# Causal attention: later keys zeroed by GpSimd on the exponentials, mask of the scores added by TensorE, one plain maximum for two heads

### What is the reference?

```python
q_in = _apply_rope(xh, sin, cos).reshape(B, S, E)
q = (q_in @ Wq.T + bq).reshape(B, S, H, D)      # B = 8, S = 512, H = 16, D = 16
k = (q_in @ Wk.T + bk).reshape(B, S, H, D)
v = (x @ Wv.T + bv).reshape(B, S, H, D)
scores = jnp.einsum('bqhd,bkhd->bhqk', q, k) * scale
causal = jnp.tril(jnp.ones((S, S), dtype=bool))
scores = jnp.where(causal[None, None], scores, -jnp.inf)
attn = jax.nn.softmax(scores, axis=-1)
ctx = jnp.einsum('bhqk,bkhd->bqhd', attn, v).reshape(B, S, E)
x1 = _layer_norm(x + ctx @ out_proj_w.T + out_proj_b, ln1_w, ln1_b)
```

### Which lines change?

The later keys are no longer masked in the transposed scores. ScalarE takes the exponential of all that it reads, and GpSimd then sets the entries of later keys to zero in the 128x128 blocks on the diagonal, two heads at once (`zero_later_keys`); the values wait for it. The small matmuls that add -BIG now follow the plain scores, with a mask of the other orientation, so VectorE takes one plain maximum over both heads, as in stage A. GpSimd's queue in stage D is put in a new order (`causal_group`): the layer norm's weight and bias, and the two halves of the rotation, are separate pieces between the selects. `scale_output` and `shift_output` are the two halves of `apply_weights`.

```diff
--- before.py
+++ after.py
@@ -135,8 +135,7 @@
         k.zone(*zones["turn"])
         r1, r2, r3 = (k.sb(n, [P, TB, D // 2]) for n in ("r1", "r2", "r3"))
         k.zone(*zones["masks"])
-        mask_s = k.sb("mask_s", [P, S])
-        identh, mask_k = (k.sb(n, [P, 2, P], BF16) for n in ("identh", "mask_k"))
+        identh, mask_q = (k.sb(n, [P, 2, P], BF16) for n in ("identh", "mask_q"))
         k.zone(*zones["work"])
         w = {n: k.sb(f"w{n}", [P, KC, D]) for n in "qk"}
         x_t = k.sb("x_t", [P, KC, S])
...
@@ -226,7 +225,7 @@
         task_steps = {"q1": (0, 1, 2), "k1": (0, 3, 4), "V0": (1, 1, 2), "V1": (1, 3, 4), "xT0": (2, 1), "xT1": (2, 2),
                       "q0": (3, 1, 2), "k0": (3, 3, 4)}
         AHEAD = {"q0": 2, "k0": 2, "q1": 1, "k1": 1, "V0": 1, "V1": 1, "xT0": 2, "xT1": 2}
-    NAV, LAST_UNIT = TB, max(unit_at.values())
+    NAV, LAST_UNIT, UNITS = TB, max(unit_at.values()), len(unit_at)
     COUNT = {n: len(at) - 1 for n, at in task_steps.items()}
     COUNT.update({"m": 1, "OT": 1, "bo": 1})
     task_at = {}
@@ -369,8 +368,8 @@
             for n in "qk":
                 sp.dma_start(w[n][:], ins["w" + n].rearrange("(c p) n -> p c n", p=P)).then_inc(w_in, 16)
                 sp.dma_start(bias[n][:], ins["b" + n]).then_inc(w_in, 16)
-            sp.wait_ge(mask_made, 8)
-            for m in (identh, mask_k):
+            sp.wait_ge(mask_made, 6)
+            for m in (identh, mask_q):
                 sp.dma_start(m[HALF:P], m[0:HALF]).then_inc(mask_in, 16)
             yield "tables"
         else:
@@ -424,13 +423,19 @@
                 pe.wait_ge(stack_in[g // 2], 128 * (b + 1))
             if layer1 and i == 0:
                 pe.wait_ge(*ahead["misc_free"])
+                pe.wait_ge(mask_in, 32)
             elif layer1 and i <= STEPS:
                 pe.wait_ge(max_done, i)
             elif i >= 2:
                 pe.wait_ge(max_done, i - 1)
             for e in range(2):
                 made = pe.matmul(s_ps[:, buffer(i), e, 0:n], QS[b % 2][rows(e, KS_ROWS), NPAIR * g + pr, t * P:(t + 1) * P],
-                                 KS[b % 2][rows(e, KS_ROWS), NPAIR * g + pr, 0:n], start=True, stop=True)
+                                 KS[b % 2][rows(e, KS_ROWS), NPAIR * g + pr, 0:n], start=True, stop=not layer1)
+            if layer1:
+                for c in range(2):
+                    for e in range(2):
+                        made = pe.matmul(s_ps[:, buffer(i), e, t * P + HALF * c:n], identh[rows(e, HALF), c, :], mask_q[rows(e, HALF), c, HALF * c:P],
+                                         start=False, stop=c == 1)
             made.then_inc(s_ready, 1)
 
         def scores_t(G, u):
@@ -442,23 +447,19 @@
             for kc, at, n in part:
                 for e in range(2):
                     made = pe.matmul(out[e][:, at:at + n], KS[b % 2][rows(e, KT_ROWS), NPAIR * g + pr, kc * P:(kc + 1) * P],
-                                     QS[b % 2][rows(e, KT_ROWS), NPAIR * g + pr, S - n:S], start=kc == part[0][0], stop=not layer1,
+                                     QS[b % 2][rows(e, KT_ROWS), NPAIR * g + pr, S - n:S], start=kc == part[0][0], stop=kc == part[-1][0],
                                      skip_group_check=True)
-                    if not layer1:
+                    if kc == part[-1][0]:
                         made.then_inc(ring_ready, 1)
-                if layer1:
-                    for c in range(2):
-                        for e in range(2):
-                            made = pe.matmul(out[e][:, at:at + HALF * (c + 1)], identh[rows(e, HALF), c, :], mask_k[rows(e, HALF), c, 0:HALF * (c + 1)],
-                                             start=False, stop=c == 1, skip_group_check=True)
-                            if c == 1 and kc == part[-1][0]:
-                                made.then_inc(ring_ready, 1)
 
         def values(G, i):
             b, g = divmod(G, NG)
             kc = av_order[i]
             j, at, n = place[kc]
-            taken(pe, ("st", G, last_unit[kc], 1))
+            if layer1:
+                pe.wait_ge(zeroed, UNITS * G + last_unit[kc] + 1)
+            else:
+                taken(pe, ("st", G, last_unit[kc], 1))
             if i == 0 and G:
                 pe.wait_ge(ot_copied, G)
             if i == 0 and g == 0:
@@ -572,7 +573,6 @@
                 pe.wait_ge(*ahead["pt_free"])
                 pe.wait_ge(*ahead["x_ready"](NB - 1))
                 pe.wait_ge(w_in, 96)
-                pe.wait_ge(mask_in, 32)
             scores(1, u)
             if layer1:
                 for task in MID.get(u, ()):
@@ -637,14 +637,7 @@
             i = STEPS * G + u
             n = P * (t + 1) if layer1 else S
             dve.wait_ge(s_ready, i + 1)
-            if layer1:
-                for e in range(2):
-                    at = STEPS * e + u
-                    made = dve.tensor_tensor_reduce(s_ps[:, buffer(i), e, 0:n], s_ps[:, buffer(i), e, 0:n], mask_s[:, S - n:S], -1.0, BIG, ALU.add, ALU.min,
-                                                    nm[:, G % 2, at:at + 1])
-                made.then_inc(max_done, 1)
-                return
-            dve.tensor_reduce(nm[:, G % 2, :].rearrange("p (e u) -> p e u", e=2)[:, :, u], s_ps[:, i % 2, :, 0:n],
+            dve.tensor_reduce(nm[:, G % 2, :].rearrange("p (e u) -> p e u", e=2)[:, :, u], s_ps[:, buffer(i), :, 0:n],
                               axis=AX.X, op=ALU.max, negate=True).then_inc(max_done, 1)
 
         def split_m(G):
@@ -713,7 +706,6 @@
                 dve.wait_ge(tables_in, 32)
                 rotate_odd(b)
                 yield "rope", b
-            dve.wait_ge(mask_made, 8)
             for u in range(STEPS):
                 maxima(0, u)
                 if u < STEPS - 1:
...
@@ -928,16 +922,59 @@
             pool.memset(KS[par][:].bitcast(F32), 1.0).then_inc(ones_set, 1)
 
         def set_masks():
-            for m in (identh, mask_k, mask_s):
+            for m in (identh, mask_q):
                 pool.memset(m[:], 0.0).then_inc(mask_made, 1)
-            pool.wait_ge(mask_made, 3)
-            pool.affine_select(out=mask_s[:, S - P:S], in_=mask_s[:, S - P:S], compare_op=ALU.is_ge, fill=-BIG, base=0,
-                               pattern=[[-1, P]], channel_multiplier=1).then_inc(mask_made, 1)
+            pool.wait_ge(mask_made, 2)
             for c in range(2):
                 pool.affine_select(out=identh[:, c, :], in_=identh[:, c, :], compare_op=ALU.not_equal, fill=1.0, base=HALF * c,
                                    pattern=[[-1, P]], channel_multiplier=1).then_inc(mask_made, 1)
-                pool.affine_select(out=mask_k[:, c, :], in_=mask_k[:, c, :], compare_op=ALU.is_ge, fill=-BIG, base=-HALF * c,
-                                   pattern=[[1, P]], channel_multiplier=-1).then_inc(mask_made, 1)
+                pool.affine_select(out=mask_q[:, c, :], in_=mask_q[:, c, :], compare_op=ALU.is_ge, fill=-BIG, base=HALF * c,
+                                   pattern=[[-1, P]], channel_multiplier=1).then_inc(mask_made, 1)
+
+        def zero_later_keys(G, u):
+
+            part, _ = unit(u)
+            taken(pool, ("st", G, u, 1))
+            for kc, at, n in part:
+                block = PT[:, 2 * u:2 * u + 2, at:at + P]
+                made = pool.affine_select(out=block, in_=block, compare_op=ALU.is_ge, fill=0.0, base=0, pattern=[[0, 2], [1, P]], channel_multiplier=-1)
+            made.then_inc(zeroed, 1)
+
+        def causal_group(G, b, g):
+            rotated = g == 0 and b + 2 < NB
+            if g == 0 and b and b + 1 < NB:
+                split("k", b + 1, 0)
+            if g == 1 and b + 1 < NB:
+                split("k", b + 1, 1)
+            if rotated:
+                rstd_of(b + 2)
+            if G + 1 < GROUPS:
+                bounce_out(G + 1)
+            zero_later_keys(G, 0)
+            zero_later_keys(G, 1)
+            if g == 0 and b + 1 < NB:
+                split("q", b + 1, 1)
+            if g == 3 and b:
+                second_stage(b - 1)
+            if g == 3 and b + 2 < NB:
+                split("q", b + 2, 0)
+            if G + 1 < GROUPS:
+                bounce_in(G + 1)
+            zero_later_keys(G, 2)
+            if rotated:
+                rotate_even(b + 2)
+            if g == 1 and b + 1 < NB:
+                add_bo(b + 1)
+            zero_later_keys(G, 3)
+            zero_later_keys(G, 4)
+            if rotated:
+                rotate_odd(b + 2)
+            if g == 3 and b:
+                scale_output(b - 1)
+            zero_later_keys(G, 5)
+            if g == 3 and b:
+                shift_output(b - 1)
+            yield G, STEPS - 1
 
         if layer1:
             set_masks()
@@ -981,38 +1018,31 @@
             bounce_in(0)
         for G in range(GROUPS):
             b, g = divmod(G, NG)
+            if layer1:
+                yield from causal_group(G, b, g)
+                continue
             if g == 0 and b and b + 1 < NB:
```

(25 more changed lines are left out.)

### What does the profiler show before the change?

How to read it: one execution, slowest core, us unless ns; L and a number is a source line. 1 busy time by engine, 2 the same in 40 slices (tenths; PEclk the granted TensorE clock), 3 DMA queues, 4 the chain that set the end, 5 groups by cost and what they waited for, 6 DMA issues and landing times.

```text
span 1985.3 us, 31507 instructions
## 1 busy us (share of the span) xinstructions
PE 1773.5 (89%) x10372; PEld 1106.1 (56%) x10372; DVE 1303.5 (66%) x3520; ACT 838.6 (42%) x1713; POOL 751.5 (38%) x960
## 2 busy tenths in 40 slices
PE   3899999998899999999888887889888898899996
PEld 2233333333358888888777674444444444477785
DVE  2677777776735555556667676666766667567775
ACT  1366666676742222222333432445554544522221
POOL 2222233322223334334432323435543632146666
PEclk8699999998789999999998998898998998899998
DMA  6533554435110000000011172344324423020000
GB/s 150 126 71 91 118 130 118 93 85 120 45 36 1 0 0 0 0 1 17 11 57 52 44 137 67 83 98 95 77 61 97 109 71 90 3 84 27 19 19 25
DMA packets 91343, 125.46 MB, mean 63 GB/s; under 512 B 13736, under 2 KB 45888, under 8 KB 91200
## 3 DMA queue, kind: packets, MB, share of 16 engines
q1 hardware_dynamic: 85056, 121.54, 26.0%
q0 software_dynamic: 6144, 2.12, 0.6%
HBM read 80.55 MB, written 42.99 MB: 62 GB/s over the span
## 4 chain that ended last, share of the span: by engine, by line
PE 65%; DVE 14%; DMA 7%; issue 5%; ACT 4%; POOL 3%; SPq 1%; DVEq 0%; POOLq 0%; ACTq 0%
PE banks L111 31%; PE banks L468 8%; PE banks L432 6%; PE banks L444 6%; PE banks L502 5%; PE banks L511 4%; DVE banks L643 4%; DMA A_QS<-A_scratch_m 3%; ACT A_PT L809 2%; DMA A_scratch_m<-A_MT 2%; PE banks L487 1%; PE banks L452 1%; DVE banks L1866 1%; DVE C_nmax L1868 1%; DMA A_KS<-A_scratch_k 1%
## 5 line engine op out<-in xcount | busy, mean ns | idle before, releaser
L647 DVE TENSOR_REDUCE A_nm<-banks 128x2 f32<-128x1024 f32 x256 | 310.3, 1223 | 148.2 <-PE banks L432 147.9
L809 ACT ACTIVATE A_PT<-banks 128x512 f32<-128x512 f32 x512 | 277.9, 595 | 173.4 <-PE banks L444 170.3
L643 DVE CUSTOM_DVE_ANT_0 banks<-banks,D_mask_s 128x128 f32<-128x128 f32 (+3 forms) x512 | 240.3, 515 | 141.9 <-PE banks L432 140.9
L809 ACT ACTIVATE D_PT<-banks 128x512 f32<-128x512 f32 (+1 forms) x384 | 181.1, 523 | 225.3 <-PE banks L452 223.7
L111 PE MATMUL banks<-B_w_hi,B_x_hi 128*128 128x512 f32 x512 | 206.2, 403 | 1.4 <-DVE A_o_tmp L676 1.4
L111 PE MATMUL banks<-B_w_hi,B_x_lo 128*128 128x512 f32 x512 | 204.1, 399 | 0.0
L111 PE MATMUL banks<-B_w_lo,B_x_hi 128*128 128x512 f32 x512 | 203.8, 398 | 0.0
L1463 DVE SCALAR_TENSOR_TENSOR all_X<-banks,B_gates,all_X 128x256 f32 (+1 forms) x160 | 77.0, 481 | 143.8 <-PE banks L111 142.8
L432 PEld LDWEIGHTS banks<-A_KS,A_QS 48*128 48x128 f32 x512 | 51.8, 198 | 201.2 <-issue 152.6
L1615 POOL TENSOR_TENSOR B_acc_b<-B_acc_b,B_scaled 128x256 f32<-128x256 f32 x160 | 118.6, 741 | 117.3 <-ACT B_scaled L1558 109.4
L432 PE MATMUL banks<-A_KS,A_QS 48*128 48x512 f32 x512 | 136.2, 529 | 25.5 <-DMA A_KS<-A_scratch_k 21.1
(11 more groups left out here) (305 smaller groups left out, 3848.3 us busy)
## 6 DMA issues: line engine op xcount, KB each, us to landing
A_QS<-A_scratch_q SPq DMA_DIRECT2D x32, 256.0 KB, 3.9
A_KS<-A_scratch_k SPq DMA_DIRECT2D x32, 256.0 KB, 6.8
D_QS<-D_scratch_q SPq DMA_DIRECT2D x32, 256.0 KB, 3.9
D_KS<-D_scratch_k SPq DMA_DIRECT2D x32, 256.0 KB, 6.9
all_X<-in_x_dram SPq DMA_DIRECT2D x8, 512.0 KB, 7.9
A_c_t<-in_ctxT_dram SPq DMA_DIRECT2D x8, 512.0 KB, 9.1
A_scratch_q<-A_q_hi SPq DMA_DIRECT2D x16, 256.0 KB
A_scratch_q<-A_q_lo SPq DMA_DIRECT2D x16, 256.0 KB
```

What stands on the lines that cost most here:

```text
L643: made = dve.tensor_tensor_reduce(s_ps[:, buffer(i), e, 0:n], s_ps[:, buffer(i), e, 0:n], mask_s[:, S - n:S], -1.0, BIG, ALU.add, ALU.min, ...
L647: dve.tensor_reduce(nm[:, G % 2, :].rearrange("p (e u) -> p e u", e=2)[:, :, u], s_ps[:, i % 2, :, 0:n], axis=AX.X, op=ALU.max, negate=Tru ...
L809: act.activation(PT[:, 2 * u + e, 0:n], ring[:, bank_of[key], 0:n], ACT.Exp, scale=DH ** -0.5).then_inc(act_took, 1)
```

### How fast was the old version?

| what | value |
|---|---|
| median of 3 runs | 1977.7 us (1971.28 to 1982.25) |
| the profiled execution's own time, and its span | 1987.12 us, 1985.3 us |
| busy over the span: PE, PEld, DVE, ACT, POOL | 1773.5, 1106.1, 1303.5, 838.6, 751.5 us |
| mean granted TensorE clock over the span | 0.930 |
| busy in 1400 to 1500 us (stage D): PE, DVE, ACT, POOL | 88.91, 71.71, 52.06, 52.10 us |
| busy in 1500 to 1600 us (stage D): PE, DVE, ACT, POOL | 87.79, 63.73, 47.57, 42.23 us |
| busy in 1600 to 1700 us (stage D): PE, DVE, ACT, POOL | 85.27, 70.49, 53.14, 33.34 us |

### What was predicted before the run?

TensorE, roughly 88% busy, sets the causal stage's pace; the gain is in its waits for VectorE. About half of 90 us, less what turns into the next wait, gives 28 us: 1977.7 - 28 = about 1950 us, range 1924 to 1977.

### Did it help?

Slower: a run takes 2.2% more time than it did.

The changed kernel takes 2022.76 us (median of 4 runs, 2020.74 to 2025.27), the kernel before 1979.97 us: a ratio of 1.0219, 95% interval 1.0174 to 1.0263. It is slower, where faster was forecast. Ratios are taken over fast runs alone, so they differ a little from the ratio of the medians given.

What follows compares the result with a forecast made beforehand.

Steps and rivals of the forecast that it cites:

- VectorE's shorter maxima: Causal stage, VectorE: maxima of a step fall from 1.31 us to an estimated 0.8 us, some 4 us a group.
- The 28 us of gain: Causal stage: about half of TensorE's 90 us of waits, less what turns into the next wait, over some 30 groups.
- the waits named: TensorE waiting for VectorE: 24.8 us before the maxima's transpose, 20.4 us for output scaling's bank, part of 44.4 us weight loads.
- TensorE's work: TensorE keeps its work: as many small mask products, about 0.23 us each, move from transposed to plain scores.
- GpSimd's load: GpSimd gains eight selects of 128x256 per group, an estimated 0.45 us each, 3.6 us a group.
- half busy to about three quarters: GpSimd's busy share in the causal stage, before and after gaining the selects, 3.6 us a group.
- the values read a zeroed block two steps after its exponential, so mostly nothing waits: Causal stage: two steps between exponential and values' products leave time for GpSimd's select, so mostly no wait.
- one microsecond for a group with the rotation: A group with the rotations leaves GpSimd nearly full and may cost a microsecond.
- The rival named in the prediction: GpSimd's in-order queue holds back values, 2 us in half the groups, VectorE gain hidden: about 2008 us; slower chance 0.09.

### Why was the prediction wrong?

The main cause of the slowdown: GpSimd executes its queue in order, and the change put long instructions ahead of selects for which TensorE waits, and one beside a short VectorE instruction for which TensorE waits. The kernel went from 1979.97 to 2022.76 us (ratio 1.0219). With the rotation moved behind the selects the ratio was 1.0022 (interval 0.9984 to 1.0059), with the shift of the layer norm moved to the next batch 1.0078 (1.0041 to 1.0115), with both 0.9953 (0.9917 to 0.9989), all work kept each time. These places are shown to be the cause; how the loss passes through stall and clock is read from the traces.

- **VectorE's shorter maxima were right.** The prediction had the maxima of a step fall from 1.31 to about 0.8 us; they took 0.82 us.
- **The 28 us of gain came out near, but not by the waits named.** The prediction took half of TensorE's 90 us of waits for VectorE, less what turns into other waits. With the selects left out and all else of the change kept, the kernel ran at 0.9878 of the kernel before (0.9798 to 0.9959), about 24 us. But from 1229 to 1780 us TensorE's waits for VectorE hardly changed in sum: those of the matmuls for the transposed maxima and the output scaling fell from 45.2 to 35.6 us, that of the weight loads for a maximum rose from 46.8 to 54.9 us. From the first to the last copy of a group's values the stage became 22.1 us shorter, with TensorE 11.3 us less idle and 10.8 us less busy, at a granted clock of 0.93 instead of 0.91 and with 64 mask products fewer in this stretch. That the sum is near is in part luck.
- **TensorE's work was right.** The mask products are as many as before, and these 24 us are gained with them between the scores and the maxima.
- **GpSimd's load was right for a select and its order was not.** A select was put at 0.45 us and took 0.42; GpSimd went from 0.42 to 0.56 busy from 1229 to 1780 us, below the "half busy to about three quarters" of the prediction, so in the mean it wasn't short of time. The step that failed was "the values read a zeroed block two steps after its exponential, so mostly nothing waits", with one microsecond for a group with the rotation. The steps of slack help only if the select runs when its exponential is done. The change puts 3.9 us of rotation ahead of the select of the fourth of the six units of a group and 3.9 us ahead of that of the last. In batch 3 the exponentials were done 3.73 and 5.76 us before these selects began, and TensorE stood 1.22 and 2.56 us for them. Groups with the rotation went from 17.5 to 22.6 us and the groups behind them from 15.6 to 17.7 us: about 7 us a batch where one was allowed.
- **The clock was left out.** The recorded waits of matmuls for selects are only 18.8 us between 1229 and 1780 us. After the 2.56 us stall TensorE was granted 1.2 GHz for 12 us, and four projection products took 2.00 us instead of 1.06. Against the kernel with the selects left out, which has the same 3529 matmuls between the first copy of a group's values and the last, TensorE was 18.8 us longer idle and 40.0 us longer busy (460.6 against 420.6 us), at a mean clock of 0.85 against 0.93. So about two thirds of these 58.8 us are the same work done slower. The prediction priced a stall at its own length.
- **The collision of the two engines was not seen.** The new order ends the fourth group with the shift (128x1024, 2.33 us), just when VectorE forms the difference of the maxima (128x16), which TensorE then transposes. In batch 3 that took 2.28 us instead of 0.176 and ended with the shift, and TensorE waited 2.68 us. The fourth group rose from 15.1 to 17.1 us, and with only the shift moved fell to 14.4, while the mean of the difference fell from 705 to 292 ns. The Trainium skill, in "SBUF — State Buffer", section "Who interferes with whom", describes a port pair shared by VectorE and GpSimd: a VectorE instruction with two SBUF inputs contends with a GpSimd instruction that reads SBUF, and the order of issue decides which of the two is blocked. The trace agrees: the difference started 0.09 us later and took 2.28 us beside GpSimd's 2.33.
- **The rival named in the prediction came close:** GpSimd's queue holding back the values, about 2008 us, with a chance of 0.09 for anything slower by over 0.5%. Its mechanism is the one found. It was 15 us too cheap although it gave away the gain of the cheaper maxima as hidden, and the kernel without selects does gain: it had neither the slow clock nor the collision.

What stays open: how the 43 us divide between the stalls, the slow clock and the collision. Against the kernel before, the stretch from the first to the last copy of a group's values grew by 36.7 us, 29.3 us of it TensorE's busy time and 7.4 us its idle time, but this doesn't say which stall brought which slow stretch. By their ratios the moves give back 39 us for the rotation, 28 for the shift, and 53 for both. That is 14 us less than the sum of the two, which the intervals of the four ratios would allow as chance; with both moved the shift's new place also holds back selects (9.1 us of waits). That the slow clock follows from the stalls is read from the order of events in the trace; the kernel before has stretches at 0.50 too (1360 to 1366 us is one), and no run changed the clock alone.

### What carries over to other kernels?

When a step on the path is handed to an engine with spare time, list that engine's queue in order with durations, and check for each new instruction what stands directly ahead of it when its input is ready; the busy share says nothing of it. Put long work behind the instruction that others wait for, in a group where the engine is otherwise idle. Also see which short instructions of the other engines fall beside the long ones. Price a stall of TensorE with the slow stretch that follows it, where the trace shows one: here the same matmuls took 460.6 us instead of 420.6.

### What did the runs show of the hardware?

- In batch 3 of the changed kernel, after the idle stretch of 2.56 us (and 1.22 us shortly before), the granted clock was 0.50 for 12 us, although TensorE was recorded busy all of that time; four products of 128x256 took 2.00 us instead of 1.06.
- A 128x16 difference on VectorE with both inputs in SBUF took up to 2.28 us beside a 128x1024 GpSimd instruction, and 1.23 us beside a 128x512 one, against a median of 0.176 us; the plain maxima, which read PSUM, took 1.16 to 1.23 us for 128x1024 all through the stage.
- A select of 128x256 in place on GpSimd took 0.42 us in the mean, a two-input instruction of 128x512 on GpSimd took 1.29 us.
